# Duplicate edges resolved in windows of 512, centring moved one stage later, first block merged, in a two-network graph kernel

## The chip, the cores and the metric

One core of a Trainium2 chip. The metric is the device time of one execution in microseconds, median of several runs.

## What is computed

x is 100000 x 64 (float32), src and dst hold 25000 edges, dst sorted. LN is a layer norm without scale over the 64 columns.

```python
def _L0_gnn_ref(x, src, dst, W1, b1, W2, b2):
    for l in range(L):                       # L = 2
        agg = jax.ops.segment_sum(x[src], dst, num_segments=N_NODES)
        h = x + agg
        h = jnp.tanh(h @ W1[l] + b1[l])
        x = h @ W2[l] + b2[l]
    return x
...
        m_ij = jax.nn.relu(jax.nn.relu(edge_input @ eW1 + eb1) @ eW2 + eb2)
        m_i = jax.ops.segment_sum(m_ij, r, num_segments=h.shape[0])
        agg = jnp.concatenate([h, m_i], axis=1)
        h_out = h + (jax.nn.relu(agg @ nW1 + nb1) @ nW2 + nb2)
...
    x = _layernorm(x + _L0_gnn_ref(x, src, dst, ...), axis=-1)
    x = _layernorm(x + _L1_gnn_ref(x, edge_index, ...), axis=-1)
```

Here edge_input is h[src] beside h[dst], and r is src.

## The kernel before

The edges lie in 196 tiles of 128; a step takes two tiles (256 edges) and one chunk of 1024 node rows, so there are 98 steps. Tables in HBM: agg0 (the first layer's sums), rec (per node 3 x 64: sum of the second layer, centred x plus b2, first-layer x), msum (message sums), h and hT. Several stages run one after the other, each a block of its own with a barrier behind it:

- Preparation: indices are read, turned on PE into columns (col, gat), and ACT issues 14 DMAs that zero agg0.
- Stage 1: POOL gathers x[src] into xs_all, 28 steps ahead, and adds the edge values into agg0 by indirect DMAs with add. Two edges of one group with the same destination would collide within the adds in flight. So scatter_rows on DVE counts for each edge the earlier ones with the same destination and moves all but the first to rows of their own behind row N, and eq (equal_pairs) times values on PE (group_sums) puts the whole sum on each of them. POOL waits before each group until the adds of the group before have landed (added0). ACT copies the sums from PSUM to vout, a ring of four. Beside it DVE centres x (rsum, mean, x0c, recs) and SP writes recs, half of it zeros, to rec.
- Stage 2, the first layer: POOL gathers agg0[src] (as_ring), PE, ACT and DVE compute first-layer x for the edges' sources (ye to x1e) and for the chunk (yd to x1o), and POOL adds the edge sums into rec. SP loads rowbc, xin and ain and writes x1o. Every seventh step ACT issues 1.8 MB of zeros to msum.
- Stage 3: second layer, first layer norm, messages of the second network, adds into msum. Last stage: node update, second layer norm.

Each engine has one queue of instructions in program order, written out by hand; in stage 2 at step t DVE works on yeT of t + 1, x1e of t - 1, ye and yd of t + 2, eq and x1o of t - 1. SP at step t waits for eq2 and loads rowbc of t + 1, then xin and ain of t + 3, then writes x1o of t - 1.

## Time and profile before

| | us |
|---|---|
| median of 3 runs | 2941.38 |
| lowest and highest | 2931.87, 2952.21 |
| profiled execution | 2952.38 |
| its span, first to last instruction | 2950.6 |
| busy: PE, DVE, ACT, POOL | 1810.7, 1606.5, 966.1, 1871.2 |

Durations in the profile are from the one profiled execution. An engine's idle time before an instruction is given with what released it; "issue" means that the profile shows no wait. An indirect DMA's duration on POOL is its issue, not its transfer.

### The profile page before, as it was taken

Reading aid. Unit: us, or ns where it says so; the run is one execution under the profiler, and the core shown is the slowest. Engines: PE = TensorE matmul, PEld = TensorE weight load, DVE = VectorE, ACT = ScalarE, POOL = GpSimd, SP = SyncE. Lnnn points to the kernel's source line nnn. Section 1 sums busy time; section 2 is a strip of 40 time slices with the busy share of each in tenths; the row PEclk is TensorE's granted clock in tenths of the full one; section 3 lists DMA queues with packets and bytes.
Section 4 is the critical chain, followed back from the end, with each engine's and each line's share of the span. In section 5 each row is a group of like instructions: output and inputs, shape, how many; then the busy total and the mean of one; then the engine's idle time right before and its main releaser. Section 6 shows DMA issues by size and latency. Waiting matters only on the chain. (4 is left out here: it accounts for less than half of the span.)

```text
span 2950.6 us, 37890 instructions
## 1 busy us (share of the span) xinstructions
PE 1810.7 (61%) x10098; PEld 1406.7 (48%) x10098; DVE 1606.5 (54%) x5424; ACT 966.1 (33%) x2158; POOL 1871.2 (63%) x1479
## 2 busy tenths in 40 slices
PE   0132222223166666667642777787778778699998
PEld 0132222222155555555532555565556556477776
DVE  1487777778133333333312666666667677355555
ACT  0000000000022222222211545545545455477776
POOL 4667888855557776777655777777777776222222
PEclk9999999999988888888866989989999899799999
DMA  9488777777267777777744777777777676588886
GB/s 374 99 202 187 171 169 175 176 169 187 60 165 192 167 187 172 171 192 170 191 103 130 207 197 193 205 200 200 201 199 206 187 203 181 153 270 271 271 270 196
DMA packets 526391, 562.01 MB, mean 190 GB/s; under 512 B 226780, under 2 KB 384746, under 8 KB 522598
## 3 DMA queue, kind: packets, MB, share of 16 engines
q1 hardware_dynamic: 403698, 436.97, 50.0%
q0 software_dynamic: 116032, 70.74, 17.3%
q10 hardware_dynamic: 6452, 51.88, 4.3%
q8 instruction: 87, 1.43, 0.2%
q14 instruction: 122, 1.00, 0.1%
HBM read 334.49 MB, written 224.90 MB: 190 GB/s over the span
## 5 line engine op out<-in xcount | busy, mean ns | idle before, releaser
L145 PE MATMUL bank<-xs_all,eq 128*128 128x64 f32 x784 | 190.8, 425 | 553.1 <-ACT vout L333 372.4
L145 PEld LDWEIGHTS bank<-xs_all,eq 128*128 128x128 f32 x784 | 174.6, 328 | 569.5 <-issue 390.4
L151 POOL DMA_INDIRECT rec<-vout,scat_sum x196 | 314.1, 1603 | 185.7 <-issue 172.2
L151 POOL DMA_INDIRECT agg<-vout,scat_d x196 | 317.6, 1621 | 162.1 <-ACT vout L333 100.7
L151 POOL DMA_INDIRECT msum<-vout,scat_s x196 | 318.5, 1625 | 142.0 <-issue 69.8
L1090 POOL TENSOR_TENSOR fin<-res,rstd 128x512 f32<-128x512 f32 x98 | 102.1, 1042 | 305.6 <-DVE rstd L963 288.5
L156 POOL DMA_INDIRECT xs_all<-in_x_dram,gat_s x196 | 213.0, 1087 | 86.4 <-issue 51.8
L156 POOL DMA_INDIRECT as_ring<-agg,gat_s x196 | 202.3, 1032 | 68.2 <-issue 58.8
L156 POOL DMA_INDIRECT rg<-rec,gat_s x196 | 202.7, 1034 | 66.4 <-issue 59.1
L333 ACT COPY vout<-bank 128x128 f32<-128x128 f32 x98 | 26.0, 265 | 653.8 <-DMA agg<-vout,scat_d 564.5
L156 POOL DMA_INDIRECT rg<-rec,gat_d x196 | 196.9, 1005 | 59.7 <-issue 57.6
L521 DVE TENSOR_TENSOR ye<-xs_all,as_ring 128x128 f32<-128x128 f32 x98 | 28.5, 291 | 346.0 <-DMA as_ring<-agg,gat_s 345.4
L1016 PEld LDWEIGHTS bank<-nw,hidN 128*128 128x128 f32 x1568 | 190.3, 192 | 46.4 <-issue 46.4
L1016 PE MATMUL bank<-nw,hidN 128*128 128x64 f32 x1568 | 185.5, 272 | 0.0
L138 DVE TENSOR_SCALAR eq<-rowbc,col_d 128x256 f32<-128x256 int32 x392 | 124.0, 358 | 105.7 <-PE bank L145 93.1
L474 ACT ACTIVATE hidE<-bank,b1c 128x128 f32<-128x128 f32 x98 | 36.0, 367 | 434.0 <-PE bank L567 278.7
L145 PEld LDWEIGHTS bank<-x1e,eq 128*128 128x128 f32 x784 | 133.9, 241 | 79.9 <-issue 77.1
L526 DVE TENSOR_TENSOR yd<-xin,ain 128x512 f32<-128x512 f32 x98 | 67.7, 691 | 163.6 <-DMA ain<-agg 160.7
L1061 DVE TENSOR_TENSOR res<-base,bank 128x512 f32<-128x512 f32 x98 | 67.3, 687 | 163.6 <-PE bank L1016 163.2
L560 PE MATMUL bank<-ident,yd 128*128 128x128 f32 x392 | 81.5, 344 | 120.1 <-DVE yd L526 95.3
L1029 ACT COPY hmT<-bank 64x512 f32<-64x512 f32 x196 | 113.5, 579 | 105.8 <-PE bank L997 103.4
L145 PE MATMUL bank<-me,eq 128*128 128x64 f32 x784 | 119.1, 301 | 40.7 <-issue 40.2
(141 smaller groups left out, 4942.7 us busy)
## 6 DMA issues: line engine op xcount, KB each, us to landing
rch<-rec SPq DMA_DIRECT2D x98, 768.0 KB
rec<-recs SPq DMA_DIRECT2D x98, 512.0 KB
agg<-zeros ACTq DMA_DIRECT2D x14, 1792.0 KB
rowbc<-rows_dst SPq DMA_DIRECT2D x196, 128.0 KB
rowbc<-rows_src SPq DMA_DIRECT2D x196, 128.0 KB
ain<-agg SPq DMA_DIRECT2D x98, 256.0 KB
rec<-x1o SPq DMA_DIRECT2D x98, 256.0 KB
msum<-zeros ACTq DMA_DIRECT2D x14, 1792.0 KB, 8.8
```

The source lines that it names most:

```text
L138: last = nc.vector.tensor_scalar(eq[:, t % 2, j, :], rowbc[:, t % 2, which, :], col[n][:, t * G + j:t * G + j + 1], None, ALU.is_equal)
L145: last = nc.tensor.matmul(psum[:, j * D:(j + 1) * D], eq[:, t % 2, i, j * P:(j + 1) * P], values(i), start=(i == 0), stop=(i == G - 1))
L151: nc.gpsimd.indirect_dma_start(table, bass.IndirectOffsetOnAxis(ap=index[:, t * G + j:t * G + j + 1], axis=0), vout[:, t % FOUR, j, :], No ...
L156: nc.gpsimd.indirect_dma_start(to, None, table, bass.IndirectOffsetOnAxis(ap=index[:, t * G + j:t * G + j + 1], axis=0)).then_inc(landed, 16)
L474: nc.scalar.activation(hidE[:, t % 2, :], bank[1][:, 0:P], ACT.Tanh, bias=b1c[:, 0:1]).then_inc(hide2, 1)
L521: nc.vector.tensor_tensor(ye[:, a % 2, :, :], xs_all[:, a * G:(a + 1) * G, :], as_ring[:, a % DEEP, :, :], ALU.add).then_inc(ye2, 1)
L526: nc.vector.tensor_tensor(yd[:, a % 2, :], xin[:, a % FOUR, :], ain[:, a % FOUR, :], ALU.add).then_inc(yd2, 1)
L560: last = nc.tensor.transpose(bank[4][:, q * P:(q + 1) * P], yd[:, n % 2, q * P:(q + 1) * P], ident[:, :])
L1016: last = nc.tensor.matmul(bank[4 + a % 2][:, r * D:(r + 1) * D], hidN[:, a % 2, place:place + P], nw2[:, :], start=True, stop=True)
L1029: nc.scalar.copy(hmT[of, a % DEEP, s * 512:(s + 1) * 512], bank[a % 2][of, :]).then_inc(hmT5[s], 1)
L1061: nc.vector.tensor_tensor(res[:, a % FOUR, :], base[:, a % 2, :], bank[4 + a % 2][:, :], ALU.add).then_inc(res5, 1)
L1090: nc.gpsimd.tensor_tensor(by_row(fin[:, a % 2, :]), by_row(res[:, a % FOUR, :]), over_cols(rstd[:, a % 2, :], ROWS), ALU.mult).then_inc(fi ...
```

## The change

- The first block is merged with stage 1. The zeros of agg0 wait for the zeros in SBUF alone, POOL gathers as soon as gat_s is there, and DVE's work on the weights comes behind its loop.
- For dst, groups become windows of four tiles (512 edges) in stages 1 and 2: POOL issues four gathers, waits, then four adds; rowbc comes once a window. eq keeps only pairs of tiles i >= j, 1280 columns a window, and window_sums has 10 matmuls where two groups had 8. Stage 3 keeps two tiles for src, with 3 matmuls instead of 4.
- The centring of x leaves stage 1. In stage 2 it works on xin (rsum ahead of first-layer x, mean, xcen and recs behind it), and both parts go to rec in one DMA of 512 bytes a row. SP waits for cen2 ahead of xin and for xc2 ahead of that write.
- SP zeroes the sum part of rec (256 bytes a row) and all of msum in stage 1, with two steps of each behind every window's rowbc, and ACT's seventh-step zeros go.
- rec's parts two and three are exchanged, and the tables have 512 rows more.

```diff
+WIN = 4
+WINS = TILES // WIN
...
+SPARE = 4 * P
...
-        agg0 = dram("agg0", [TABLE, D])
-        rec = dram("rec", [TABLE, WIDE])
-        msum = dram("msum", [TABLE, D])
+        agg0 = dram("agg0", [TABLE + SPARE, D])
+        rec = dram("rec", [TABLE + SPARE, WIDE])
+        msum = dram("msum", [TABLE + SPARE, D])
...
+        def pair(slot, i, j):
+            at = (i * (i + 1) // 2 + j) * P
+            return eq[:, slot, at:at + P]
+
+        def equal_pairs(n, slot, rows, first, count, eq_ready):
+            for i in range(count):
+                at = i * (i + 1) // 2 * P
+                last = nc.vector.tensor_scalar(eq[:, slot, at:at + (i + 1) * P], rows[:, 0:(i + 1) * P],
+                                               col[n][:, first + i:first + i + 1], None, ALU.is_equal)
             last.then_inc(eq_ready, 1)
...
+        def window_sums(slot, psum, values, count):
+            for j in range(count):
+                for i in range(j, count):
+                    last = nc.tensor.matmul(psum[:, j * D:(j + 1) * D], pair(slot, i, j),
+                                            values(i), start=(i == j), stop=(i == count - 1))
             return last
...
+        def scatter_add(table, index, first, count, slot, added):
+            for j in range(count):
...
+                        for u in range(-2, WINS):
+                            a = u + 2
+                            if a < WINS:
                                 if a >= 2:
                                     sp.wait_ge(eq1, a - 1)
                                     sp.wait_ge(scat1, a - 1)
...
+                                for n in "ds":
+                                    sp.dma_start(rowbc[n][:, a % 2, :],
+                                                 window_rows(lists[n][1], a * WIN, WIN)).then_inc(rows1[a % 2], 16)
+                            if u == 0:
+                                sp.wait_ge(zeros_made, 1)
+                                sp.dma_start(rec[TABLE:TABLE + SPARE, :].rearrange("(p r) w -> p (r w)", p=P),
+                                             zeros[:, 0:4 * WIDE]).then_inc(zeroed1, 16)
+                                sp.dma_start(msum[TABLE:TABLE + SPARE, :].rearrange("(p r) d -> p (r d)", p=P),
+                                             zeros[:, 0:4 * D]).then_inc(zeroedm, 16)
+                            if u >= 0:
+                                for a in range(u * 2, u * 2 + 2):
+                                    sp.dma_start(rec_chunks[a, :, :, 0:D], by_row(zeros[:, 0:512])).then_inc(zeroed1, 16)
+                                    sp.dma_start(chunk_of(msum, a), zeros[:, 0:512]).then_inc(zeroedm, 16)
+                        sp.wait_ge(zeroed1, 16 * (STEPS + 1))
...
+                        first_gathers = 12
+                        for u in range(-first_gathers, WINS):
+                            a = u + first_gathers
+                            if a < WINS:
+                                for b in (2 * a, 2 * a + 1):
+                                    if b == 0:
+                                        pool.wait_ge(index_s, 1)
+                                        carry_waits(pool)
+                                    elif b >= DEEP:
+                                        pool.wait_ge(g_in[b % DEEP], gathered(0, b - DEEP))
+                                        carry_waits(pool)
+                                    for j in range(G):
+                                        gather(x, gat["s"], b, j, xs_all[:, b * G + j, :], g_in[b % DEEP])
+                            if u >= 0:
+                                if u == 0:
+                                    pool.wait_ge(zeroed0, 16 * (ZDMAS + 1))
                                 else:
...
+                                    pool.wait_ge(added0, u * (16 * WIN))
+                                pool.wait_ge(v1, u + 1)
+                                pool.wait_ge(sidx1, u + 1)
                                 carry_waits(pool)
...
+                                scatter_add(agg0, scat["d"], u * WIN, WIN, u % FOUR, added0)
...
+                        act.wait_ge(zeros_made, 1)
+                        flat = agg0[0:TABLE, :].rearrange("(z p r) d -> z p (r d)", z=ZDMAS, p=P)
+                        for z in range(ZDMAS):
+                            act.dma_start(flat[z, :, :], zeros[:, :]).then_inc(zeroed0, 16)
...
+                        for u in range(WINS):
+                            act.wait_ge(sums1, u + 1)
+                            if u >= FOUR:
+                                act.wait_ge(added0, (u - FOUR + 1) * (16 * WIN))
+                            nc.scalar.copy(vout[:, u % FOUR, :, :], bank[4 + u % 2][:, 0:WIN * D]
...
+                    def scatter_rows(dve, u, n, window, count, done):
+                        for k in range(WIN):
+                            own, at = k % window, (k - k % window) * P
                             last = nc.vector.scalar_tensor_tensor(
...
+                                out=seen[:, k, 0:(own + 1) * P], in0=rowbc[n][:, u % 2, at:at + (own + 1) * P],
...
+                        for u in range(WINS):
+                            dve.wait_ge(rows1[u % 2], 32 * turn(u, 2))
+                            if u >= 2:
+                                dve.wait_ge(sums1, u - 1)
+                            equal_pairs("d", u % 2, rowbc["d"][:, u % 2, :], u * WIN, WIN, eq1)
+                            scatter_rows(dve, u, "d", WIN, 2 * u + 1, sidx1)
+                            scatter_rows(dve, u, "s", G, 2 * u + 2, scat1)
...
+                        for u in range(WINS):
+                            pe.wait_ge(eq1, u + 1)
+                            for b in (2 * u, 2 * u + 1):
+                                pe.wait_ge(g_in[b % DEEP], gathered(0, b))
+                            if u >= 2:
+                                pe.wait_ge(v1, u - 1)
+                            window_sums(u % 2, bank[4 + u % 2], lambda i: xs_all[:, u * WIN + i, :], WIN).then_inc(sums1, 1)
...
+                            a = t + 3
+                            if here(a) and a % 2 == 1:
+                                u = a // 2
+                                if u >= 2:
+                                    sp.wait_ge(eq2, u - 1)
+                                sp.dma_start(rowbc["d"][:, u % 2, :],
+                                             window_rows(rows_dst, u * WIN, WIN)).then_inc(rows2[u % 2], 16)
                             a = t + LEAD
                             if here(a):
                                 if a >= FOUR:
                                     sp.wait_ge(yd2, a - FOUR + 1)
+                                    sp.wait_ge(cen2, a - FOUR + 1)
                                 sp.dma_start(xin[0:parts(a), a % FOUR, :], chunk_of(x, a)).then_inc(xd_in[a % FOUR], 16)
                                 sp.dma_start(ain[:, a % FOUR, :], chunk_of(agg0, a)).then_inc(xd_in[a % FOUR], 16)
                             a = t - 1
                             if here(a):
                                 sp.wait_ge(x1_made, a + 1)
...
+                                sp.wait_ge(xc2, a + 1)
+                                sp.dma_start(rec_chunks[a, :, :, D:3 * D], recs[:, a % FOUR, :, :]).then_inc(x1_out[a % FOUR], 16)
...
+                        for u in range(-GATHER_LEAD, WINS + ADD_LAG):
+                            if u + GATHER_LEAD < WINS:
+                                for a in range(2 * (u + GATHER_LEAD), 2 * (u + GATHER_LEAD) + 2):
+                                    if a >= DEEP:
+                                        pool.wait_ge(ye2, a - DEEP + 1)
+                                        carry_waits(pool)
+                                    for j in range(G):
+                                        gather(agg0, gat["s"], a, j, as_ring[:, a % DEEP, j, :], g_in[a % DEEP])
+                            a = u - ADD_LAG
+                            if a >= 0:
                                 pool.wait_ge(v2, a + 1)
                                 if a >= 1:
...
+                                    pool.wait_ge(added1, a * (16 * WIN))
                                 carry_waits(pool)
...
+                                scatter_add(sum_rows, scat_sum, a * WIN, WIN, a % FOUR, added1)
...
-                                if t % 7 == 6:
-                                    act.dma_start(flat[t // 7, :, :], zeros[:, :]).then_inc(zeroedm, 16)
...
+                            if here(b) and b % 2 == 1:
+                                u = b // 2
+                                dve.wait_ge(rows2[u % 2], 16 * turn(u, 2))
+                                if u >= 2:
+                                    dve.wait_ge(sums2, u - 1)
+                                equal_pairs("d", u % 2, rowbc["d"][:, u % 2, :], u * WIN, WIN, eq2)
+                            if here(t):
+                                nc.vector.tensor_reduce(rsum[:, :], by_row(xin[:, t % FOUR, :]), AX, ALU.add).then_inc(rs2, 1)
                             if here(b):
...
                                 dve.wait_ge(x1_ps, b + 1)
...
+                                if b >= FOUR:
+                                    dve.wait_ge(x1_out[b % FOUR], 16 * turn(b - FOUR, FOUR))
+                                nc.vector.tensor_tensor(recs[:, b % FOUR, :, 0:D], by_row(bank[6][:, :]),
                                                         over_rows(b2r[:, :], ROWS), ALU.add).then_inc(x1_made, 1)
+                            if here(t):
+                                dve.wait_ge(rs2, t + 1)
+                                nc.vector.tensor_scalar(mean[:, :], rsum[:, :], 1.0 / D, None, ALU.mult).then_inc(mean2, 1)
+                                dve.wait_ge(mean2, t + 1)
+                                nc.vector.tensor_tensor(by_row(xcen[:, :]), by_row(xin[:, t % FOUR, :]),
+                                                        over_cols(mean[:, :], ROWS), ALU.subtract).then_inc(cen2, 1)
+                                dve.wait_ge(cen2, t + 1)
+                                if t >= FOUR:
+                                    dve.wait_ge(x1_out[t % FOUR], 16 * turn(t - FOUR, FOUR))
+                                nc.vector.tensor_tensor(recs[:, t % FOUR, :, D:2 * D], by_row(xcen[:, :]),
+                                                        over_rows(b2m[:, :], ROWS), ALU.add).then_inc(xc2, 1)
...
+                            if here(a) and a % 2 == 1:
+                                u = a // 2
+                                pe.wait_ge(eq2, u + 1)
                                 pe.wait_ge(x1e2, a + 1)
...
+                                if u >= 1:
+                                    pe.wait_ge(v2, u)
+                                window_sums(u % 2, bank[3], lambda i: x1e[:, u % 2, i, :], WIN).then_inc(sums2, 1)
...
+                                                    rg[:, a % DEEP, :, D:2 * D], ALU.add).then_inc(ze3, 1)
...
```

## Rows read from the trace of the kernel before

**Rows 1.** The page's 40 slices of the span, busy tenths of POOL.
```profile
POOL 4667888855557776777655777777777776222222
```
**Rows 2.** Stretches: bounds, us, busy us (count) by engine, PEclk, DMA share, GB/s.
```profile
106.60:300.00 193.40, 56.74 (x232) 51.66 (x232) 147.50 (x542) 7.16 (x27) 133.66 (x97) 1.00 0.76 175
300.00:599.90 299.90, 84.80 (x351) 77.94 (x351) 219.48 (x792) 11.67 (x44) 242.57 (x176) 1.00 0.76 173
599.90:783.70 183.80, 47.26 (x196) 43.26 (x195) 112.79 (x409) 6.90 (x26) 97.57 (x61) 1.00 0.65 144
...
821.70:1503.20 681.50, 463.15 (x2503) 365.92 (x2502) 229.91 (x647) 166.64 (x371) 475.75 (x360) 0.83 0.73 177
1503.20:1554.00 50.80, 15.54 (x84) 13.18 (x82) 6.58 (x18) 3.70 (x10) 24.92 (x17) 0.63 0.42 82
...
1617.80:2540.30 922.50, 723.59 (x4237) 540.42 (x4236) 623.94 (x2111) 458.14 (x1058) 687.40 (x556) 0.92 0.70 193
```
**Rows 3.** Groups of indirect DMAs on POOL: busy us, mean ns | idle before, releasers.
```profile
L151 POOL DMA_INDIRECT agg<-vout,scat_d x196 | 317.6, 1621 | 162.1 <-ACT vout L333 100.7 <-issue 48.0 <-DMA agg<-vout,scat_d 13.3
L151 POOL DMA_INDIRECT rec<-vout,scat_sum x196 | 314.1, 1603 | 185.7 <-issue 172.2 <-ACT vout L495 12.3 <-DVE ye L521 1.2
L156 POOL DMA_INDIRECT xs_all<-in_x_dram,gat_s x196 | 213.0, 1087 | 86.4 <-issue 51.8 <-POOLq L196 26.9 <-DMA agg<-vout,scat_d 5.2
L156 POOL DMA_INDIRECT as_ring<-agg,gat_s x196 | 202.3, 1032 | 68.2 <-issue 58.8 <-POOLq L265 8.8 <-DMA rec<-vout,scat_sum 0.6
```
**Rows 4.** Timeline of the start: start us, duration us, what, [idle before <-releaser].
```profile
1.48 3.08 POOL L204 MEMSET zeros<- 128x3584 f32 x1
...
7.33 22.91 ACTq L229 DMA_DIRECT2D agg<-zeros  x14
...
8.93 0.26 DVE L250 TENSOR_SCALAR gat_s<-col_s 128x196 int32<-128x196 f32 x1
...
31.49 1.16 POOL L156 DMA_INDIRECT xs_all<-in_x_dram,gat_s  x1 [26.94 <-POOLq L196]
```
**Rows 5.** Stretches of the start, as rows 2.
```profile
15.00:75.00 60.00, 0.00 (x0) 0.00 (x0) 1.91 (x2) 0.00 (x0) 33.15 (x35) 1.00 1.02 415
75.00:90.00 15.00, 1.97 (x8) 1.78 (x8) 5.32 (x23) 1.28 (x1) 11.34 (x13) 1.00 0.41 77
```
**Rows 6.** Timeline of POOL in stage 2: an ordinary step, a burst, the tail.
```profile
1039.12 1.63 POOL L151 DMA_INDIRECT rec<-vout,scat_sum  x1 [0.49 <-issue]
1041.06 1.58 POOL L151 DMA_INDIRECT rec<-vout,scat_sum  x1 [0.30 <-issue]
...
1045.92 1.62 POOL L151 DMA_INDIRECT rec<-vout,scat_sum  x1 [0.61 <-issue]
...
1056.70 1.62 POOL L151 DMA_INDIRECT rec<-vout,scat_sum  x1 [4.46 <-issue]
...
1533.28 1.55 POOL L151 DMA_INDIRECT rec<-vout,scat_sum  x1 [2.42 <-issue]
```
**Rows 7.** Timeline of DVE in stage 2, around two loads.
```profile
1037.62 0.63 DVE L138 TENSOR_SCALAR eq<-rowbc,col_d 128x256 f32<-128x256 int32 x2
...
1038.96 0.27 DVE L513 TENSOR_TENSOR x1e<-bank,b2r 128x128 f32<-128x128 f32 x1
...
1042.56 0.29 DVE L521 TENSOR_TENSOR ye<-xs_all,as_ring 128x128 f32<-128x128 f32 x1 [3.32 <-DMA as_ring<-agg,gat_s]
1043.77 0.69 DVE L526 TENSOR_TENSOR yd<-xin,ain 128x512 f32<-128x512 f32 x1 [0.92 <-DMA ain<-agg]
...
1051.31 0.61 DVE L138 TENSOR_SCALAR eq<-rowbc,col_d 128x256 f32<-128x256 int32 x2
...
1059.19 0.69 DVE L526 TENSOR_TENSOR yd<-xin,ain 128x512 f32<-128x512 f32 x1 [1.37 <-DMA ain<-agg]
```
**Rows 8.** Groups of the centring work on DVE in stage 1, columns as rows 3.
```profile
L376 DVE TENSOR_REDUCE rsum<-x 128x8 f32<-128x512 f32 x98 | 66.1, 674 | 0.0
...
L386 DVE TENSOR_TENSOR recs<-x0c,b2m 128x512 f32<-128x512 f32 x98 | 67.8, 692 | 23.5 <-DMA rec<-recs 18.6 <-issue 2.3
```

316 lines of the change are left out of this document (98 added, 218 removed).

## Prediction

> **What bounds the kernel now.** I read the stretches first, then the queue of the busiest engine, then the chains inside one step. In the page's slices POOL is the fullest row in the first two thirds, and it drops to 2 only in the last fifth [rows 1]. The ranges are: preparation to 31.5 us, stage 1 to 783.7, stage 2 (first layer) to 1554, stage 3 to 2540.3, the last stage after it. In each range I make a budget of POOL: its busy time, plus 0.30 us that stands before every one of its indirect DMAs even when nothing holds it [rows 6], and what is left is waiting [rows 2].
> - 300 to 599.9 us: 299.9 - 242.6 - 176 x 0.3 = 4.5 us of waiting. Stage 1 with gathers between the adds is POOL's own issue time. The step is 6.80 us ((599.9 - 106.6 - 30.6 of waiting in the next line) / 68 steps).
> - 106.6 to 300: 193.4 - 133.7 - 29.1 = 30.6 us, all near its start.
> - 599.9 to 783.7, the 30 steps that have only adds: 183.8 - 97.6 - 18.3 = 67.9 us. Two adds go out, then POOL waits until both have landed. A step is 6.13 us.
> - 821.7 to 1503.2, 90 steps of stage 2: 681.5 - 475.8 - 108 = 97.8 us. The step is 7.57 us where POOL's own is 2 x (1.60 + 0.3) + 2 x (1.03 + 0.3) = 6.47 us [rows 3].
> - 1503.2 to 1554, adds only: 50.8 - 24.9 - 5.1 = 20.8 us.
> - 1617.8 to 2540.3, stage 3: 922.5 - 687.4 - 166.8 = 68.3 us over 98 steps: POOL again.
> PE is at 0.68 of its time in stage 2 (463.2 of 681.5) and DVE at 0.34, so neither sets it.
> Where stage 2's 97.8 us lie: an ordinary step of POOL is 6.8 us (1039.12 to 1045.92) and the one behind the zeroing of msum is 10.8 us (1045.92 to 1056.70, of which 4.46 idle) [rows 6]. ACT issues 1.8 MB of zeros every seventh step, 14 times, and the landing of the adds is late behind it: 14 x 4 = 56 us. The rest is landings a little late. Close beside POOL's 6.47 runs a second loop: eq ends at 1038.25, SP then issues rowbc, xin, ain, and yd starts at 1043.77, 5.5 us later; yd (0.69) and eq (0.63) close it, 6.8 us. Behind a burst the 5.5 are 7.3 (eq ends 1051.92, yd 1059.19) [rows 7].
>
> **Part by part.**
> *First block merged.* Today gat_s is there at 9.2 us (8.93 + 0.26), but POOL's first gather is at 31.49, since the block ends only when ACT has issued the 14 zero DMAs (7.33 + 22.9 us) [rows 4]. After it POOL starts at 9.5. 60 gathers take 106.6 - 31.5 = 75.1 us today, 1.25 each; the 52 that now stand ahead of the first add take 65 us, to 75. The first add also needs the zeros of agg0 and the first vout, and ACT copies that only behind its zero and weight DMAs. The DMA engines are full (share 1.02, 415 GB/s) to 75 us and not in the next window [rows 5]. I put the end of the zeros at 78; they now start when POOL's memset ends, 4.6 instead of 7.3. But SP is no longer held back: the DVE can do windows 0 to 3 before anything waits for an add, so SP also issues six windows of rowbc (3 MB), the spare rows and the zeros of rec and msum for four windows (4.5 MB), against 1 MB there now: 6.5 MB / 415 GB/s = 16 us. First add 78 - 3 + 16 = 91 us; bounds 78 (SP's traffic fits in holes) and 106 (no gain). POOL then waits 91 - 75 = 16 us.
> *Stage 1, four adds between waits.* Adds and gathers stay 392, so 317.6 + 213.0 + 117.6 = 648 us of POOL as now [rows 3]. The waits: at the start 16 instead of none; the 30.6 behind the first add go, as DVE, PE and row loads are four windows ahead by 91 us (3 left). 36 windows have four gathers (at least 5.0 us) behind their adds, which cover a landing: 1. The last 13 windows stand alone. A bare landing leaves POOL 2.4 idle (1533.28) [rows 6], today's average under traffic is 67.9 / 30 = 2.3 beyond the 0.3; 13 x 2.4 = 31, bounds 27 and 13 x 5 = 65 (a burst of SP at each). Sum: 9.5 + 648 + 16 + 3 + 1 + 31 = 708.5 for the last add against 783.7: **-75 us**, bounds -90 and -35. DVE has room: it works 219.5 of 299.9 us now [rows 2], loses 2.2 us of each step (rsum 0.67, recs 0.69 and x0c of the same form [rows 8], and a mean over 8 columns, which I put at 0.17), and compares 1280 columns a window where it compared 1024.
> *Centred x moved to stage 2.* One load of x (25.6 MB) goes for good. Writes to rec stay two passes of 256 and 512 bytes a row, only exchanged; the zeros of msum now lie in stage 1, in small parts on SP. DVE gets 2.2 us a step more in stage 2 and stands at 2.55 (229.9 / 90) + 2.2 + 0.2 = 5.0 of 6.5 or more: hidden, if its waits overlap. SP's queue: rec waits for xc2 too, and xin for cen2; both belong to the DVE's step before, so both have come when the old wait on x1_made or eq2 ends. Behind SP's wait on cen2 stand the loads of xin and ain, and then yd.
> *Stage 2, windows.* POOL's floor per window is 2 x 6.47 = 12.9 us. The waits for landed adds have four gathers (5.3 us) as cover; the worst landing in the trace, behind the 1.8 MB burst, needed the cover of two gathers (2.7) plus 4.5 idle, 7.2, and that burst is gone. The load loop changes: rowbc comes every second step, so only one yd in two is near its eq. Per window: 5.5 (eq to yd) + 0.69 + the odd step's rest (1.0 for x1o, yeT, x1e from 1038.25 to 1039.23, ye 0.29, the added 2.2) 3.5 + yd 0.69 + eq of 1280 columns instead of 512, 1.6 = 12.0 us; with 7.3 for the 5.5, 13.8 [rows 7]. It is beside POOL's 12.9, not over it, in the ordinary case. I take 13.5 per window, between 12.9 and 13.8 nearer the upper, since two loops of nearly one length don't add without loss and rec's write is twice as many bytes. Today 681.5 / 45 = 15.14. So 45 x 1.64 = -74, bounds -101 (12.9) and 0 (15.14). The first add needs one more step of the pipeline, with longer DVE steps: +5. The tail of four windows: 4 x (3 x 1.86 + 1.55 + 2.4) = 38, against 50.8, with one late landing: -10. **Stage 2: -79 us**, bounds -110 and -5.
> *Stage 3 and last.* Three pairs instead of four in the duplicate sums: less PE and DVE under a POOL-bound step, so 0; at most the 10 us by which the sums are late now, and the exchanged columns of rec have the same strides.
>
> Sum: -75 - 79 = -154. The profiled execution took 2952.4 us, so 2798; it lies 11 us over the median of 2941.4, so the median should be near 2787, rounded **2790**.
>
> **A rule weighed.** The DVE operations that move with centred x slow POOL a little: in stage 1, where they run now, a gather takes 1087 ns and an add 1621, in stage 2 1032 and 1603 [rows 3]. That is 196 x 0.073 = 14 us, which moves from stage 1 to stage 2 and cancels. The Trainium skill ("SBUF — State Buffer", Who interferes with whom) goes further: a VectorE instruction with two SBUF inputs contends with a GpSimd instruction that reads SBUF, and the second to issue blocks until the first is done. By this rule in full the trace of stage 1 should show gathers longer by a whole 0.69 us, and it doesn't.
>
> **The rivals.**
> (a) Stage 2 stays at the pace of its loads: the eq-to-yd stretch rises from 5.5 to about 8.5 us, because ain now queues behind 512 KB of rec instead of 256. For it: yd waits for ain today; against: with an ordinary load the loop has 1 us to spare, and the densest traffic gave 7.3. Then stage 2 gives only -5: 2952 - 80 = 2872, as a median 2861.
> (b) POOL's floor is reached everywhere and the first add comes at 78: -90 - 110 = -200, median 2741. For it: only POOL has no room at all; against: two loops beside it.
> (c) The two added operations with two SBUF inputs hold POOL for their full 0.69 us each in stage 2: 12.9 + 4 x 0.69 = 15.7 per window, 45 x 0.56 = +25 instead of -74: 2798 + 99 = 2897, median 2886. The gathers of stage 1 speak against it [rows 3].
> (d) The slower side. SP takes everything in order: a late cen2 or x1_made holds the next xin and ain, which hold yd, which is ahead of cen2. If that ring costs a full window per two loads, stage 2 must lose what stage 1 gives: the window must pass 15.14 + (75 + 5 - 10) / 45 = 16.7 us for no gain, and 17.3 for 1% slower, so eq to yd over 10.8 us. Taken at 18 us: +129 + 5 - 10 - 75 = +49, median 2990. No load in the trace comes near 10 us [rows 7].
> (e) It doesn't do what it says at the start: ACT or SP traffic keeps the first add at 106, and each lone window meets a burst: -35 in stage 1, median 2827. That is inside the range.
>
> **How the numbers follow.** Forecast (2760 to 2835, with e) 0.66; (a) 0.15; (b) 0.10; (c) 0.03; (d) 0.03; nothing won on balance (within 1%, which is about what a measurement of this kernel can tell from no change) 0.03. The range leaves out (c), (d), no gain and the outer part of (b): 2745 to 2865. Faster by over 1%: 0.94; within 1%: 0.03; slower: 0.03.
>
> **What the new profile would show.** First gather near 9.5 us and first add to agg0 near 91; last add near 708. In stage 1 nearly no idle before an add except in the last 13 windows, about 2.4 to 3 us each. In stage 2 fours of adds and gathers, 13.5 us apart, no step of 10 us; DVE busy 0.7 or more; yd waiting for ain in every second step. Stage 3 as long as now, within 10 us. The prediction is wrong if the window in stage 2 is over 14.5 us (look at what yd, ye or the vout copy waits for), or if the first add stays past 100 us.

## The result, and the profile after

The changed kernel takes **2737.3 us** (median of 10 runs, 2731.5 to 2741.1); the kernel before, beside it on the same chip, 2946.9 (10 runs, 2931.9 to 2965.6). The ratio is 0.929, 95% interval 0.927 to 0.931. The forecast was 2790 with 2745 as its low end: the direction came, the mechanism in the main, and the gain is larger than my range gave room to. The profiled execution took 2730.5 us.

The page's 40 slices, busy tenths of POOL. It is now at 8 from the first slices on, where before it stood at 4 to 7 [rows 1]:
```profile
POOL 7688888866588888888667777777777784122222
```
Stretches of the changed kernel, columns as before; the first two answer [rows 5], the others [rows 2]:
```profile
15.00:75.00 60.00, 4.53 (x20) 4.34 (x20) 7.13 (x32) 0.00 (x0) 45.38 (x48) 1.00 1.02 406
75.00:90.00 15.00, 7.89 (x36) 7.70 (x36) 8.08 (x37) 1.93 (x3) 3.76 (x3) 1.00 0.95 246
```
```profile
86.90:557.70 470.80, 176.73 (x787) 170.39 (x787) 211.98 (x978) 14.15 (x38) 382.88 (x288) 1.00 0.69 160
557.70:684.40 126.70, 34.67 (x155) 33.37 (x155) 33.16 (x155) 3.35 (x9) 82.80 (x52) 1.00 0.47 84
...
723.80:1314.10 590.30, 437.22 (x2627) 355.89 (x2626) 415.45 (x998) 154.53 (x318) 480.36 (x360) 0.88 0.79 203
1314.10:1354.00 39.90, 19.47 (x122) 16.51 (x122) 17.97 (x43) 5.24 (x11) 25.58 (x17) 0.72 0.51 98
1410.80:2320.90 910.10, 700.43 (x4043) 513.40 (x4041) 620.41 (x2108) 459.49 (x1058) 688.96 (x556) 0.92 0.71 196
```
Two words are used below. A landing is the moment at which the transfers of the adds have ended and their semaphore lets POOL go on; cover is what POOL issues between its last add and its wait for that landing.

The same budget as in the prediction, busy time plus 0.30 us for each indirect DMA: from 86.9 to 557.7, 470.8 - 382.9 - 86.4 = 1.5 us of waiting, and a window takes 470.8 / 36 = 13.08 us. In the 13 windows with adds alone, 126.7 - 82.8 - 15.6 = 28.3 us, 2.2 each. In stage 2, 590.3 - 480.4 - 108 = 1.9 us of waiting where it was 97.8, and a window takes 590.3 / 45 = 13.12 us. DVE works 415.5 of 590.3 us there. In stage 3 it is 910.1 - 689.0 - 166.8 = 54.3 instead of 68.3.

POOL's groups (busy us, mean ns | idle before, releasers), against [rows 3]:
```profile
L156 POOL DMA_INDIRECT agg<-vout,scat_d x196 | 324.2, 1654 | 97.3 <-issue 59.0 <-ACT vout L296 33.3 <-DMA agg<-vout,scat_d 5.0
...
L156 POOL DMA_INDIRECT rec<-vout,scat_sum x196 | 320.4, 1635 | 79.4 <-issue 59.2 <-ACT vout L483 12.8 <-DMA rec<-vout,scat_sum 7.1
...
L161 POOL DMA_INDIRECT as_ring<-agg,gat_s x196 | 201.7, 1029 | 68.0 <-issue 57.0 <-POOLq L195 8.6 <-DMA rec<-vout,scat_sum 2.4
...
L161 POOL DMA_INDIRECT xs_all<-in_x_dram,gat_s x196 | 191.3, 976 | 65.5 <-issue 51.8 <-DVE gat_s L331 6.1 <-ACT vout L296 3.7
```
Idle ahead of the adds fell from 162.1 to 97.3 us and from 185.7 to 79.4, of which 59 each is the fixed gap. The gathers of stage 1 went from 1087 to 976 ns; those of stage 2 stayed (1032, 1029), though the centring work is beside them now. The adds became longer, from 1621 to 1654 ns and from 1603 to 1635.

The start, against [rows 4]; the second fence is POOL alone, around its first add, the third ACT behind its last DMA issue:
```profile
9.39 0.26 DVE L331 TENSOR_SCALAR gat_s<-col_s 128x196 int32<-128x196 f32 x1
...
10.63 1.22 POOL L161 DMA_INDIRECT xs_all<-in_x_dram,gat_s  x1 [6.07 <-DVE gat_s L331]
```
```profile
75.01 0.94 POOL L161 DMA_INDIRECT xs_all<-in_x_dram,gat_s  x1 [0.31 <-issue]
86.88 1.88 POOL L156 DMA_INDIRECT agg<-vout,scat_d  x1 [10.93 <-ACT vout L296]
```
```profile
84.38 1.28 ACT L296 ACT_TABLE_LOAD   x1 [84.38 <-issue]
85.68 0.65 ACT L296 COPY vout<-bank 128x256 f32<-128x256 f32 x2
```
ACT issues the zero fills and then the weight loads until 84.4 us, and only then copies the first sums to vout; that copy releases the first add.

Stage 2 on POOL [rows 6], on DVE [rows 7], and SP's loads between:
```profile
912.16 1.67 POOL L156 DMA_INDIRECT rec<-vout,scat_sum  x1 [0.30 <-issue]
914.13 1.56 POOL L156 DMA_INDIRECT rec<-vout,scat_sum  x1 [0.30 <-issue]
916.00 1.02 POOL L161 DMA_INDIRECT as_ring<-agg,gat_s  x1 [0.30 <-issue]
...
919.89 0.94 POOL L161 DMA_INDIRECT as_ring<-agg,gat_s  x1 [0.30 <-issue]
921.14 1.74 POOL L156 DMA_INDIRECT rec<-vout,scat_sum  x1 [0.30 <-issue]
```
```profile
908.38 1.30 DVE L143 TENSOR_SCALAR eq<-rowbc_d,col_d 128x128 f32<-128x128 int32 x4
...
915.32 0.69 DVE L514 TENSOR_TENSOR yd<-xin,ain 128x512 f32<-128x512 f32 x1 [2.33 <-DMA ain<-agg]
...
921.04 0.29 DVE L509 TENSOR_TENSOR ye<-xs_all,as_ring 128x128 f32<-128x128 f32 x1 [1.87 <-DMA as_ring<-agg,gat_s]
```
```profile
909.70 0.33 SPq L420 DMA_DIRECT2D rowbc_d<-rows_dst  x1
910.12 0.40 SPq L427 DMA_DIRECT2D xin<-in_x_dram  x1
910.57 0.42 SPq L428 DMA_DIRECT2D ain<-agg  x1
```
The load loop is as forecast, every second yd waits for ain, 5.6 us behind the end of eq (909.68 to 915.32). But DVE also waits for a gather, so it runs at POOL's pace, and POOL at 921.14 waits for nothing.

### The profile page after: what moved, and what is told of

It reads as the page before. It is cut to its first block and busy times, and to the rows that moved or that the text cites. A ratio compares the mean times of both kernels' runs of the same rounds, so it can differ in the third digit from the quotient of the medians.

```text
span 2728.4 us, 37655 instructions
## 1 busy us (share of the span) xinstructions
PE 1801.7 (66%) x10294; PEld 1416.7 (52%) x10294; DVE 1576.5 (58%) x5225; ACT 951.0 (35%) x2060; POOL 1864.3 (68%) x1479
## 5 line engine op out<-in xcount | busy, mean ns | idle before, releaser
L150 PE MATMUL bank<-xs_all,eq 128*128 128x64 f32 x980 | 220.7, 422 | 401.6 <-ACT vout L296 301.0
L150 PEld LDWEIGHTS bank<-xs_all,eq 128*128 128x128 f32 x980 | 212.7, 331 | 409.8 <-issue 349.5
L156 POOL DMA_INDIRECT msum<-vout,scat_s x196 | 321.1, 1638 | 120.6 <-issue 64.2
L156 POOL DMA_INDIRECT agg<-vout,scat_d x196 | 324.2, 1654 | 97.3 <-issue 59.0
L156 POOL DMA_INDIRECT rec<-vout,scat_sum x196 | 320.4, 1635 | 79.4 <-issue 59.2
L143 DVE TENSOR_SCALAR eq<-rowbc_d,col_d 128x128 f32<-128x128 int32 (+3 forms) x392 | 129.0, 405 | 328.4 <-issue 259.4
L161 POOL DMA_INDIRECT rg<-rec,gat_s x196 | 205.6, 1049 | 66.0 <-issue 59.1
L161 POOL DMA_INDIRECT as_ring<-agg,gat_s x196 | 201.7, 1029 | 68.0 <-issue 57.0
L161 POOL DMA_INDIRECT xs_all<-in_x_dram,gat_s x196 | 191.3, 976 | 65.5 <-issue 51.8
L296 ACT COPY vout<-bank 128x256 f32<-128x256 f32 x49 | 18.1, 373 | 542.3 <-DMA agg<-vout,scat_d 526.9
L150 PEld LDWEIGHTS bank<-x1e,eq 128*128 128x128 f32 x980 | 129.3, 208 | 33.4 <-issue 25.7
L590 PEld LDWEIGHTS bank<-w2bd,hd 128*128 128x128 f32 x784 | 114.3, 216 | 34.6 <-issue 30.9
L563 PE MATMUL bank<-ident,yd 128*128 128x128 f32 x392 | 73.2, 317 | 89.4 <-DVE yd L514 82.8
L724 PE MATMUL bank<-zdT,w1bd 128*128 128x512 f32 x196 | 129.3, 746 | 3.5 <-issue 2.3
```

Source lines behind the costliest of these rows:

```text
L143: last = nc.vector.tensor_scalar(eq[:, slot, at:at + (i + 1) * P], rows[:, 0:(i + 1) * P], col[n][:, first + i:first + i + 1], None, ALU.i ...
L150: last = nc.tensor.matmul(psum[:, j * D:(j + 1) * D], pair(slot, i, j), values(i), start=(i == j), stop=(i == count - 1))
L156: nc.gpsimd.indirect_dma_start(table, bass.IndirectOffsetOnAxis(ap=index[:, first + j:first + j + 1], axis=0), vout[:, slot, j, :], None, ...
L161: nc.gpsimd.indirect_dma_start(to, None, table, bass.IndirectOffsetOnAxis(ap=index[:, t * G + j:t * G + j + 1], axis=0)).then_inc(landed, 16)
L563: last = nc.tensor.transpose(bank[4][:, q * P:(q + 1) * P], yd[:, n % 2, q * P:(q + 1) * P], ident[:, :])
L590: last = nc.tensor.matmul(bank[6][:, q * P:(q + 1) * P], hd[:, b % 2, q * P:(q + 1) * P], w2bd[0][:, :], start=True, stop=True)
```

## Experiments

Stage times below are read from the trace of each run: stage 1 to the end of the last add to agg0, stage 2 and 3 from there to the last add to rec and to msum. The ratio is against the kernel before on the same chip, with its 95% interval. The last stage is 409 to 411 us in all.

| kernel | stage 1 | stage 2 | stage 3 | median | ratio |
|---|---|---|---|---|---|
| before | 783.7 | 770.3 | 986.3 | 2946.9 | 1 |
| changed | 682.8 | 669.6 | 967.0 | 2737.3 | 0.929 (0.927 to 0.931) |
| changed, second chip | 681.4 | 675.8 | 971.0 | 2732.0 | 0.930 (0.926 to 0.934) |
| changed, third chip | 682.1 | 672.8 | 955.9 | 2720.6 | 0.931 (0.928 to 0.934) |
| 1 block apart | 699.5 | 672.6 | 953.0 | 2743.2 | 0.937 (0.934 to 0.940) |
| 2 two adds | 769.8 | 752.9 | 955.0 | 2885.0 | 0.985 (0.982 to 0.988) |
| 3 bursts | 681.6 | 691.0 | 951.0 | 2734.8 | 0.934 (0.931 to 0.938) |
| 4 before, no centring in stage 1 | 793.7 | 752.7 | 974.2 | 2945.7 | 1.004 (1.001 to 1.007) |
| 5 no centring in stage 2 | 681.8 | 661.7 | 971.5 | 2721.8 | 0.925 (0.921 to 0.930) |
| 6 four pairs in stage 3 | 678.4 | 673.1 | 992.5 | 2761.1 | 0.940 (0.936 to 0.944) |
| 7 sixteen windows first | 687.4 | 671.7 | 965.3 | 2740.4 | 0.933 (0.929 to 0.937) |
| 8 spread gathers | 672.0 | 671.1 | 971.8 | 2725.4 | 0.925 (0.919 to 0.930) |
| 9 lag of three | 681.0 | 670.8 | 980.2 | 2741.6 | 0.930 (0.924 to 0.936) |
| 10 before, three pairs | 786.2 | 761.6 | 976.4 | 2931.3 | 0.993 (0.990 to 0.997) |
| 11 sums later | 681.5 | 670.5 | 987.0 | 2756.9 | 0.937 (0.931 to 0.942) |
| 12 filled TensorE | 679.8 | 673.2 | 965.3 | 2730.5 | 0.934 (0.931 to 0.938) |
| 13 spread and filled | 671.5 | 670.1 | 964.4 | 2716.8 | 0.930 (0.927 to 0.933) |
| 14 before, no bursts | 780.2 | 723.4 | 967.2 | 2886.8 | 0.988 (0.985 to 0.992) |

Stages 1 and 2 repeat within 1 to 6 us between the three profiles of the changed kernel. Stage 3 took 951 to 972 in nine profiles that leave it as the change has it (mean 962) and 967 to 986 in three that leave it as before (mean 976); so stage 3 is judged by the timed runs. Experiments 5 to 7 ran on the second chip and 12 to 14 on the third, beside the changed kernel; the others are compared with it through the ratio alone.

**1. The first block apart again.**
```diff
 (SP after rows_out, POOL's gathers, ACT's weights, DVE's windows)
+with nc.Block() as block:   # a block of their own
+act.wait_ge(idx_in, 96)     # ahead of the zero fill, as before
```


> The changed kernel with the first block apart again: index loads, zero fill issue and transposes end in a barrier, and only then do the gathers start. If POOL's total is what counts, the merge was worth the idle time that it took from POOL: first gather at 31.5 again, but then no wait of 10.9 before the first add, since 48 gathers of 1.28 us end at 93; first add near 93 to 97 instead of 86.9, time +6 to +12 (2743 to 2749). Rival: the whole 20.9 us by which the first gather moved come back (about 2758). Second rival: nothing, because the zero fill alone decides when the first add goes (2737).


Stage 1 lost 16.7 us and the ratio rose by 0.6 to 0.8 hundredths, 18 to 24 us. The first rival is right and I was wrong: the first gather was at 35.4, 52 gathers (not 48) followed in one go, and the first add came at 101.8 with no wait. The merge is worth about 20 us, though POOL now idles 10.9 us before its first add.

**2. Two adds between waits, windows of 512 edges kept.**
```diff
-scatter_add(agg0, scat["d"], u * WIN, WIN, u % FOUR, added0)
+scatter_add(first two tiles); two gathers
+pool.wait_ge(added0, (2 * u + 1) * (16 * G)); scatter_add(last two)
```
(the same in stage 2)


> The changed kernel with GpSimd's order of before in the first two stages: two gathers, a wait for the last adds, two adds; duplicates are still resolved among 512 edges. If four adds between waits are the gain, a landing of about 2.4 us is uncovered twice as often: in the 13 windows without gathers about +2.2 each (29 us), in the 81 with gathers +0.3 to +0.7 each (25 to 55 us); sum +55 to +85, time 2792 to 2822. Rival: the gain came from the work that was removed and from the loads' pace, the cadence matters little: under +15.


It costs 158 to 163 us against the changed kernel (0.985 against 0.929 to 0.931, x 2933), twice my sum: 87 to 88 in stage 1 and 77 to 83 in stage 2. Taken away from the changed kernel, the cadence is three quarters of the whole gain. POOL's timeline in a window with gathers:
```profile
304.70 1.66 POOL L156 DMA_INDIRECT agg<-vout,scat_d  x1 [0.30 <-issue]
306.67 1.02 POOL L161 DMA_INDIRECT xs_all<-in_x_dram,gat_s  x1 [0.30 <-issue]
308.00 0.98 POOL L161 DMA_INDIRECT xs_all<-in_x_dram,gat_s  x1 [0.30 <-issue]
310.48 1.62 POOL L156 DMA_INDIRECT agg<-vout,scat_d  x1 [1.50 <-ACT vout L305]
312.40 1.59 POOL L156 DMA_INDIRECT agg<-vout,scat_d  x1 [0.30 <-issue]
...
316.96 1.95 POOL L156 DMA_INDIRECT agg<-vout,scat_d  x1 [0.31 <-issue]
```
Two gathers (2.6 us) stand behind the adds and 1.5 us of idle time are left, 1.2 beyond the fixed gap: POOL goes on 4.1 us after the add's end (306.36 to 310.48). ACT is named as releaser, but its copy of vout, three windows further on, waits for the same landing. Four gathers, 5.1 us, cover it; two don't. The other pair of adds in the same window is covered by two gathers: from 313.99 to 316.96 there is no wait. Over the 37 windows with gathers POOL stood 1.8 us on average before the first pair and 0.5 before the second. SP issues its zero fills beside the first landing (306.6 to 310.8 us); that they make it late is likely, but no run separates it. In the windows without gathers the wait comes twice: (769.8 - 619.0) / 12.5 = 12.1 us against 9.7.

**3. The zeros of msum as bursts in stage 2.**
```diff
-sp.dma_start(chunk_of(msum, a), zeros[:, 0:512])          # stage 1
+if t % 7 == 6: act.dma_start(flatm[t // 7], zeros[:, :])   # stage 2
```


> The changed kernel with msum's zeros moved out of the first stage, back to ScalarE's queue as fourteen fills of 1.8 MB in the second stage. If those bursts were what held the second stage's loads of before, each stops them for about 6 us, of which GpSimd's lead of two windows covers some: stage 2 +15 to +50 (2752 to 2787). Rival: stage 2 is at GpSimd's floor of 12.9 us a window, and a burst is absorbed by four slots of x and by the gathers' lead: within +-5. First stage the same in both.


Stage 2 +15 to +21 us, stage 1 unchanged, as the first theory had it, at its low end (by the ratio the time rose 11 to 16 us); a window takes 611.5 / 45 = 13.59 us. Experiment 14 is its counterpart.

**4. The kernel before, without the arithmetic of centring in stage 1.**
```diff
-tensor_reduce rsum; tensor_scalar mean; tensor_tensor x0c, recs
+two tensor_scalar over 8 columns, for the semaphores
```


> The kernel before, without the arithmetic of centring in the first stage (VectorE's sum, subtraction and addition over x; the loads of x and the writes of rec are kept, rec's centred columns are left at zero). Tells why GpSimd's gathers there took 1148 ns before and 983 after. If VectorE's work makes them long: near 1000 ns in the interleaved stretch, some 20 to 30 us off the first stage. Rival: the transfers beside them do it, and they stay above 1120 ns; the first stage then moves by less than 8 us.


```profile
L151 POOL DMA_INDIRECT agg<-vout,scat_d x196 | 315.5, 1610 | 191.5 <-ACT vout L333 122.6 <-issue 41.7 <-DMA agg<-vout,scat_d 15.8
...
L156 POOL DMA_INDIRECT xs_all<-in_x_dram,gat_s x196 | 195.8, 999 | 86.4 <-issue 50.0 <-POOLq L196 27.0 <-DMA agg<-vout,scat_d 7.6
```
Each theory hits a half at most. VectorE's work does lengthen the gathers (1087 ns with it, 999 without), as the first has it, but the stage is no shorter (793.7 against 783.7 us): POOL's busy time fell by 19.3 us and its idle time before the adds rose by 29.4, from 162.1 to 191.5. From 300 to 599.9 us it waited 299.9 - 221.8 - 169 x 0.3 = 27.4 us where it was 4.5 with the centring: two shorter gathers no longer cover the landing, and what POOL saves it waits. The 10 us by which the stage became longer, more than the rival's 8, no run explains.

**5. The changed kernel without that arithmetic in stage 2.** The same edit, in stage 2 of the changed kernel.


> The changed kernel without the centring arithmetic in the second stage (VectorE's sum over x, subtraction and addition; loads and writes kept, rec's centred columns left at zero). If it hides behind GpSimd wholly, as gathers of 1029 ns in both kernels say: within 5 us, gathers 1015 to 1035 ns. Rival: it lengthens GpSimd's descriptor work there as the same arithmetic did in the first stage of before (1087 against 999 ns without it): gathers near 960, adds 15 ns shorter, stage 2 shorter by 15 to 20 us.


Here it counts: gathers 1001 ns against 1034 on the same chip, adds 1616 against 1660, 196 x (0.033 + 0.044) = 15 us, and the stage is 14.1 us shorter, the time 10.2. Against the other two profiles of the changed kernel (gathers 1029 and 1049, adds 1635 and 1638) it is 9 and 14 us of issue time, and 8 and 11 of the stage. The rival is right in kind; its gathers near 960 ns did not come. A window takes (1306.8 - 723.8) / 45 = 12.96 us.

The Trainium skill ("SBUF — State Buffer", Who interferes with whom) says that a VectorE instruction with two SBUF inputs contends with a GpSimd instruction that reads SBUF; it also infers that making a DMA's descriptors needs the write side, which such an instruction leaves free. The traces lie between the two: four such operations of 0.69 us a window, and two sums over the same columns, cost between 4 x (0.028 + 0.019) = 0.19 and 4 x (0.033 + 0.044) = 0.31 us. There is interference, a ninth of a full block of 2.76 us or less. Which of the left-out instructions causes it, no run separates.

**6. All four pairs in stage 3.**
```diff
-equal_pairs("s", ...); window_sums(..., G)       # i >= j only
+two comparisons of 256; matmuls for all i, j
```


> The changed kernel with all four pairs of tiles compared and summed in the third stage, as before: one comparison of 256 instead of 128 elements and one matmul of 128 x 64 more a step. If the dropped pair is what made the third stage 15 to 30 us shorter than before: 970 to 986 from last add to last add, total +15 to +30. Rival: the dropped pair lies beside GpSimd's work and is worth under 5 us; then the third stage's difference comes from elsewhere.


The first theory is right: +29 us, and stage 3 at 992.5 against 971.0. The change's smallest edit, which I costed at nothing, is worth at least as much as the merge of the blocks by this run.

**7. Sixteen windows of gathers first.** `first_gathers = 12` to `16`.


> The changed kernel with sixteen windows of gathers ahead of the first add instead of twelve. GpSimd waited 10.9 us there; sixteen more gathers of 1.28 us take 20.5, so the first add goes at about 97 instead of 87, and four windows with gathers (13.08) become windows without (9.7), 13.5 less: net -3 (from -1 to -6). Rival: gathers ahead are free while the zero fill runs, -10; other rival: windows without gathers lose more to landings than is saved, +5.


Stage 1 +6 us, time +8: the second rival. First add at 96.5; 16 more gathers (20 us) moved it by 9.8 from the control's 86.7, and from the first add on only 3.8 us came back, (681.4 - 86.7) - (687.4 - 96.5), as each of the 32 windows that still have gathers took 13.29 us.

**8. Gathers spread: 48 first, then 3, 4, 3, 3, 4 a window.**
```diff
-for b in (2 * a, 2 * a + 1): ... for j in range(G): gather
+end = first_gathers * WIN + 17 * (u + 1) // 5
+for tile in range(first, min(end, TILES)): gather
```


> The changed kernel with the first stage's gathers spread further: 48 ahead of the first add as now, then 3, 4, 3, 3, 4 a window instead of four, so that five windows at the end have none instead of thirteen. A window without gathers takes 9.7 us of which the adds are 7.8: eight windows give back 1.9 each, less the cover that three gathers (3.8 us) lack against four: first stage's last add at 666 to 672 instead of 681 to 683, total -10 to -16. Rival: landings need the whole 5.1 us of four gathers, then each window with three loses about 1 us and nothing is won (683 or later).


Stage 1 672.0, some 10 us less, as forecast:
```profile
86.70:616.60 529.90, 206.44 (x918) 198.96 (x917) 244.59 (x1117) 16.76 (x45) 428.70 (x317) 1.00 0.70 161
616.60:672.00 55.40, 4.50 (x20) 4.34 (x20) 0.00 (x0) 0.74 (x2) 37.54 (x25) 1.00 0.25 15
```
529.9 - 428.7 - 317 x 0.3 = 6.1 us of waiting: three gathers nearly cover a landing. This kernel is the faster one: 0.925 of before, where the changed one has 0.929 to 0.931 (the intervals overlap); kernels 12 and 13, which differ by just this edit on one chip, took 2730.5 (2729.2 to 2732.0) and 2716.8 (2715.9 to 2721.0). Experiment 7 put its extra gathers ahead of the first add, where there is no landing to cover; this one puts them behind adds that had no cover.

**9 to 12. What stage 3 pays for.**
```diff
-LEAD, GATHER_LEAD, ADD_LAG = 3, 5, 2
+LEAD, GATHER_LEAD, ADD_LAG = 3, 5, 3
```


> The changed kernel with GpSimd's adds of the third stage three steps behind instead of two. With the pair restored the third stage took 992 us against 971, GpSimd waiting 81 us for the copy of the sums against 51. If that wait is latency (the sums come just too late in the slow steps), one more step of lag takes most of the 51 us: third stage -25 to -45, median about 2700. Rival: the chain of VectorE, TensorE and ScalarE sets the step itself in the slow spells; then the wait moves to the gathers' free slots (rese) or stays, and the third stage changes by less than 8 us.


No gain (ratio as the changed kernel's); POOL still waits 71 us for the copy of the sums. One more step of lag doesn't help, so what is short there is the pace of the copies and not the time that each has.

The kernel before with the three pairs:


> The kernel before with the changed kernel's three pairs of tiles in the third stage alone (one comparison half as long, one matmul of 128 x 64 fewer a step). The four pairs put back cost the changed kernel 21 us in the third stage. If the dropped pair is a part of the change's gain, it shows by itself: third stage 960 to 972 instead of 974 to 986, total -12 to -25 against before. Rival: in the kernel before it changes nothing (within 5 us), and what the pair is worth hangs on the rest.


Total 0.7% shorter (0.3 to 1.0%), -20 us by the ratio and -14 by the medians, as expected; stage 3 is 976.4 in its one profile, not the 960 to 972 expected, and inside what the kernel before shows without the edit.

TensorE's sums moved behind the first-layer matmuls:


> The changed kernel with TensorE's sums of the third stage moved behind the first-layer matmuls of the step; they stood at its head, where each us they take lengthens the chain of transposes, first and second layer by which the step goes round. If the chain sets the step in slow spells (why one matmul more cost 21 us), the sums' 0.4 to 0.6 us leave it: third stage -15 to -30. Rival: the copy of the sums comes later by the same move and GpSimd waits longer for it: third stage +5 to +20.


The rival, and stronger: the ratio is 0.937 against 0.930, some +20 us. What stands early in TensorE's order in that stage stands there rightly.

The second chip's control shows an ordinary and a long step; TensorE, then stretches around it, then POOL:
```profile
1760.03 0.85 PE L150 MATMUL bank<-me,eq 128*128 128x64 f32 x6 [0.41 <-issue]
...
1769.51 0.80 PE L773 MATMUL bank<-eb2z,onesf 128*128 128x128 f32 x2 [2.45 <-issue]
...
1771.46 1.51 PE L150 MATMUL bank<-me,eq 128*128 128x64 f32 x6 [0.41 <-issue]
```
```profile
1764.00:1768.00 4.00, 2.65 (x20) 2.25 (x20) 1.39 (x3) 1.27 (x4) 3.39 (x3) 1.00 0.51 119
1768.00:1776.00 8.00, 6.08 (x22) 4.85 (x23) 6.08 (x21) 2.93 (x8) 3.93 (x5) 0.59 0.66 200
```
```profile
1771.50 1.22 POOL L161 DMA_INDIRECT rg<-rec,gat_d  x1 [0.30 <-issue]
1775.88 1.62 POOL L156 DMA_INDIRECT msum<-vout,scat_s  x1 [3.16 <-ACT vout L797]
```
TensorE waits 2.45 us (by the program for hide, whose relu on ACT ends at 1769.45; what held ACT the profile doesn't name), its granted clock is 0.59 over the stretch (near its lower level of 1.2 GHz), the same six matmuls take 1.51 us instead of 0.85, and POOL's add comes 3.2 us late. So I filled the waits:
```diff
+for _ in range(3): nc.tensor.matmul(bank[4][:, 2P:3P], ident, onesf)  # before wait on he3
+for _ in range(3): nc.tensor.matmul(bank[7][:, 2P:3P], ident, onesf)  # before wait on hid3
```


> The changed kernel once more, as the measure on this chip for the two variants with it: median 2725 to 2745, third stage 950 to 972 from last add to last add, granted clock 0.91 to 0.95 in it.

> The changed kernel with six matmuls of 128 x 128 a step in the third stage whose result nobody reads, three ahead of TensorE's wait for ScalarE's relu (hide) and three ahead of its wait for VectorE's he: the two waits that stand ahead of its slow spells. In the trace the long steps (10 to 12 us instead of 9.2) are steps at a granted clock of about 0.6 after TensorE had waited 2.1 to 2.5 us there. If the slow spells are what the third stage pays for, and the dropped pair only made them dearer: granted clock near 1.00 in the stage, steps near 9.2, third stage -12 to -20 against the control. Rival: the extra 1.3 us of work a step lengthen the chain more than the clock gives back: +10 to +40.

> The spread gathers of the first stage (-10 there) together with the six unread matmuls of the third: the two act in different stages and add up. By the first theory 2700 to 2712, by the rival 2735 to 2760.


Stretches of the third stage, filled kernel and then control:
```profile
1416.00:2256.00 840.00, 738.87 (x4842) 594.68 (x4841) 571.88 (x1977) 425.55 (x988) 648.11 (x539) 0.99 0.74 204
```
```profile
1416.00:2256.00 840.00, 649.34 (x3805) 474.63 (x3805) 586.09 (x1991) 435.86 (x995) 661.77 (x541) 0.94 0.75 206
```
The clock is at 0.99, and the kernel is 10 us slower than its control: the rival, at its low end. My reading, argued and not shown, is that POOL and the chain TensorE-ScalarE-VectorE go round in nearly the same 9.2 us, so that whatever lengthens the chain, clock or work, comes out. How much of the pair's 14 to 29 us is the chain's length and how much the slow spells stays open.

Together with the spread gathers: 2716.8, 13.8 less than the filled kernel alone; it lies between the two forecasts, and the two edits add up.

The second chip's control:


> The changed kernel itself, on the same chip as its three variants, to measure them against it and to see how far its third stage differs from one execution to the next (967 us from last add to last add in the first profile, 951 to 955 in three variants that leave that stage as it is). If the third stage moves by itself, it shows some other value in 945 to 970; rival: those three variants really changed it, and it shows 965 to 970 again. Median 2720 to 2745.


Stage 3 took 971.0 us there and 955.9 on the third: it differs by itself.

**14. The kernel before without bursts.** `chunk_of(msum, t)` every step on ACT instead of 1.8 MB every seventh.


> The kernel before with msum's zeros written by ScalarE's queue in 256 KB a step instead of 1.8 MB every seventh step. The bursts put into the changed kernel cost it 21 us in the second stage. In the kernel before the cadence of two adds sets the pace (14.9 to 15.0 us for four tiles without bursts, 15.14 with): second stage -5 to -12, total -5 to -12. Rival: as in the changed kernel, -20 or more; second rival: nothing, as the same bytes compete either way.


The first rival: -1.2%, 34 us, stage 2 723.4. A window's four tiles take 638.6 / 45 = 14.19 us:
```profile
814.40:1453.00 638.60, 428.36 (x2439) 347.79 (x2439) 219.34 (x633) 161.54 (x360) 478.57 (x360) 0.85 0.77 186
```
Against the three kernels of before with bursts (752.7 to 770.3) that is 29 to 47 us. It is more than in the changed kernel (15 to 21), where experiment 3 also brings the bytes themselves back into the stage. That two gathers are too little cover for a landing beside a burst, and four nearly enough, would explain it; no run shows it.

## Why the prediction missed: right in kind, wrong in three terms

**What bounds the kernel.** Right. POOL's own issue time with 0.30 us a DMA gives 1.5 and 1.9 us of waiting in the two long stretches, so POOL stood at its floor there.

**Stage 1: -75 forecast, -101 measured.** First gather 10.6 (9.5), first add 86.9 (91), last 682.8 (708.5). The DMA engines were full (share 1.02) as forecast, but the first add came within 4 us by luck in part: my sum was the end of the zeros plus SP's traffic, and what released it was ACT's copy behind its own last weight load at 84.4; whether the full DMA engines held those loads back no run separates. The lone windows waited 2.2 us each (2.4). The term that failed is "648 us of POOL as now": it is 324.2 + 191.3 + 117.6 = 633.1, 15 us less. The centring work left and the gathers shortened by 111 ns (experiment 4: 88 of them), while the adds became 33 ns longer. Of the whole -101, the first gather gave 21, POOL's busy time 15 and the idle time before the adds 65.

**The weighed rule.** "14 us, which moves from stage 1 to stage 2 and cancels" is the step behind that term, and it failed. I saw the interference and nearly its size: experiment 5 measures 9 to 15 us of it in stage 2. But POOL's busy time fell by 15.1 us in stage 1 and rose by only 5.7 in stage 2. The as_ring gathers stayed at 1029 ns although that work is beside them now: without it they are at 1001, so some 30 ns came off for another reason, and the adds of stage 1 became 33 ns longer although the work had left it; no run says why. The balance is -9 us, not 0.

**Stage 2: -79 forecast, -101 measured.** The step that failed is "I take 13.5 per window": it is 13.12 us, -91 instead of -74. Of my two reasons for more than 12.9, neither shows: with 12.0 us of load loop beside 12.9 of POOL and rec's write twice as large, POOL waited 1.9 us in 45 windows. The first add's +3 (5) and the tail's -12.5 (-10) were nearly right. All of the -101 is waiting: POOL's idle time before the adds fell by 106.3 us. By single edits it can't be taken apart without a rest: the bursts are worth 29 to 47 in the kernel before (14), the cadence 77 to 83 in the changed one (2), and the centring costs 8 to 14 (5). The two first overlap: with the cadence of two and no bursts, experiment 2 took 752.9 us where experiment 14 took 723.4.

**Stage 3: 0 forecast, -19 measured** in the two profiles, -14 to -29 by experiments 6 and 10. "Less PE and DVE under a POOL-bound step, so 0" is the step that failed: I had counted 68.3 us of POOL waiting there and did not ask for whom. POOL's adds of that stage, before and after:
```profile
L151 POOL DMA_INDIRECT msum<-vout,scat_s x196 | 318.5, 1625 | 142.0 <-issue 69.8 <-ACT vout L792 61.3 <-DMA msum<-vout,scat_s 9.7
```
```profile
L156 POOL DMA_INDIRECT msum<-vout,scat_s x196 | 321.1, 1638 | 120.6 <-issue 64.2 <-ACT vout L797 47.6 <-DMA msum<-vout,scat_s 7.6
```
They wait for ACT's copy of the sums, behind a TensorE that worked 723.6 of 922.5 us [rows 2]. The 10 us I allowed at most were half of it.

**The sum.** 26 in stage 1, 22 in stage 2, 19 in stage 3 and 1.3 in the last stage make 68 us: 2798 was forecast for the profiled execution and 2730.5 came. Some 12 of the 68 belong to the two executions that were profiled: the medians differ by 210 us and the profiled ones by 222, against 154 forecast.

**The rivals.** (a), (c) and (d) did not come: eq to yd stayed at 5.6 us, and the two-input operations cost 0.31 us a window at most, not 2.8. (e) did not come either. (b), "POOL's floor is reached everywhere", is what happened in stages 1 and 2 (-202 in all, -200 by the rival), though not by the early first add that I tied to it; "two loops beside it" was no argument against it, and 0.10 was too little. That its 2741 lies 4 us from the median is luck in part: it has nothing for stage 3 and counts from one execution. My range followed from that: it left out the outer part of a rival whose time was nearly the right one.

## What to carry to other kernels

Where a wait on landed adds ends the step, ask how many other instructions lie between the last add and the wait: two gathers (2.6 us) left one of two landings in a window uncovered, by 1.2 us, three nearly cover them, four do; resolving duplicates over more tiles buys that. Time taken off such an engine's work is lost in the wait until the cover is enough, and counts after (88 ns a gather were worth nothing in the kernel before, 47 to 77 ns a gather and add together 8 to 14 us in the changed one). And an engine's remaining waiting can be a second loop: find its releaser before an edit in that loop is costed at nothing.

## What was not expected of the hardware

- VectorE's centring work (a sum and two operations with two SBUF inputs over 512 columns a step) makes POOL's gathers longer by 28 to 88 ns each, in stage 1 most (999 to 1087 ns), and its adds by 11 to 44, not by the 0.69 us of one such operation.
- TensorE's granted clock was 0.59 over the 8 us in which it waited 2.45 us and went on, with matmuls at 1.51 instead of 0.85 us; matmuls that nobody reads kept the stage at 0.99 and cost more than they gave.
- The same fills of 25.7 MB in all cost 29 to 47 us in the kernel with two gathers of cover, against small ones at every step, and 15 to 21 in the one with four, against none in the stage.
